# Eight-core cross-attention with a gated feed-forward part: the last two head groups in one stage, and row sums by transposes

## The diff under test

The last two groups become one stage. From group 6 on there are thirteen probability slots instead of four: four more lie in the place of the query weights, the rest in that of ctx. In stage 6 TensorE does the keys, the value tiles and all scores of group 7 first, with only the first value products of group 6; the other products of group 6 and most of its projection come after, among the products of group 7. Group 7 has an output weight buffer of its own (`wo7`), loaded in stage 6, and other banks of PSUM for its sums and products. Row sums are four 128x128 transposes of `csum` and a reduction on VectorE, instead of four matmuls with a column of ones. The orders of all engines change in the first part and in groups 0 to 5 as well; at the start wv is split before the statistics of x, and x is loaded after wv. `f_x1b` and other feed-forward buffers move to the place of the keys.

The diff, cut to its core (the orders of the groups 0 to 5 are left out):

```diff
+    def slot(i, at):
+        return [sb(f"pT_hi{i}", [P, QW], F32R, at=at), sb(f"pT_lo{i}", [P, QW], F32R)]
+
+    SLOT = 2 * QW * 4
+    pT += [slot(P_SLOTS + i, wq_at + i * SLOT) for i in range(4)]
+    pT += [slot(P_SLOTS + 4 + i, ctx_at + i * SLOT) for i in range(KT - P_SLOTS - 4)]
+    wo7, wo7_raw = split_buffer("last_wo", [P, GQ, DM])
...
+    def pv_bank(g):
+        return bank(6 if g < KVH - 1 else 5)
+
+    def sum_bank(g):
+        return bank(7 if g < KVH - 1 else 4)
+
+    def u_bank(g):
+        return bank(7 if g < KVH - 1 else 6)
+
+    def p_slot(g, kt):
+        return pT[kt % P_SLOTS if g < KVH - 2 else kt]
...
                 load_ctx(c, i)
-                if (c, i) == (0, 1):
-                    sp.dma_start(xin[:, :], x).then_inc(x_ld, 16)
             if c == 0:
                 sp.dma_start(biases[:, :], biases_d).then_inc(bias_ld, 16)
                 sp.dma_start(wv_raw[:, :, :], Wv[0]).then_inc(wv_ld, 16)
+                sp.dma_start(xin[:, :], x).then_inc(x_ld, 16)
             elif c == 1:
...
+                sp.dma_start(wo7_raw[:, :, :], Wo[KVH - 1]).then_inc(last_wo_ld, 16)
                 sp.dma_start(WbT[:, :, :], WbT_d).then_inc(ffn_ld, 16)
                 sp.dma_start(RAT[:, :, :], RAT_d).then_inc(ffn_ld, 16)
                 sp.dma_start(BT[:, :], BT_d).then_inc(ffn_ld, 16)
+                sp.wait_ge(s_mm, KT * KVH)
                 sp.dma_start(bb[:, :], b_base.partition_broadcast(P)).then_inc(bb_ld, 16)
-            if g + 1 < KVH:
+            if g + 2 < KVH:
                 sp.wait_ge(o_mm, g + 1)
                 sp.dma_start(wo_raw[:, :, :], Wo[g + 1]).then_inc(wo_ld, 16)
...
         def split_wo(g, i):
-            split(wo_raw, wo, wo_ld, wo_hi_s, wo_split, 2 * g + i, g, slice(2 * i, 2 * i + 2))
-
+            half = slice(2 * i, 2 * i + 2)
+            if g < KVH - 1:
+                split(wo_raw, wo, wo_ld, wo_hi_s, wo_split, 2 * g + i, g, half)
+            else:
+                split(wo7_raw, wo7, last_wo_ld, wo_hi_s, wo_split, 2 * g + i, 0, half)
...
+        split_wk(0)
+        scaled_bias()
+        split_wv(0)
         clear_score_tail()
-        split_wk(0)
         x_rstds()
-        split_wv(0)
-        scaled_bias()
-        split_wk(1)
         for i in range(0, 2):
             split_wq(1, i)
-
-        for g in range(KVH):
-            if g + 1 == KVH:
-                for i in range(0, 2):
-                    split_wo(g, i)
-                for kt in range(0, 13):
+        split_wk(1)
+
+        for g in range(KVH - 2):
+            if g % 2 == 0:
+                split_wo(g, 0)
+                for kt in range(0, 2):
                     p_lo(g, kt)
-            elif g % 2 == 0:
-                for i in range(0, 2):
-                    split_wo(g, i)
-                for kt in range(0, 13):
+                split_wo(g, 1)
+                for kt in range(2, 13):
                     p_lo(g, kt)
                 for i in range(0, 2):
                     split_wq(g + 2, i)
                 split_wk(g + 2)
                 split_wv(g // 2 + 1)
             else:
-                for i in range(0, 2):
-                    split_wo(g, i)
-                for kt in range(0, 12):
+                for kt in range(0, 6):
                     p_lo(g, kt)
+                split_wo(g, 0)
+                for kt in range(6, 8):
+                    p_lo(g, kt)
+                split_wq(g + 2, 0)
+                for kt in range(8, 13):
+                    p_lo(g, kt)
+                split_wo(g, 1)
+                split_wq(g + 2, 1)
                 split_wk(g + 2)
-                p_lo(g, 12)
-                for i in range(0, 2):
-                    split_wq(g + 2, i)
+
+        g = KVH - 2
+        for i in range(0, 2):
+            split_wo(g, i)
+        for kt in range(0, 13):
+            p_lo(g, kt)
+        split_wo(g + 1, 0)
+        for kt in range(0, 13):
+            p_lo(g + 1, kt)
+        split_wo(g + 1, 1)
...
         def p_hi(g, kt):
             n = keys_in(kt)
             act.wait_ge(ex_s, len(STEPS) * g + step_of(kt) + 1)
-            need(act, pv_mm, KT * g + max(0, kt - P_SLOTS + 1))
-            act.activation(pT[kt % P_SLOTS][0][0:n, :], sT[0:n, kt, :], ACT.Copy).then_inc(p_hi_s, 1)
+            if g < KVH - 2:
+                need(act, pv_mm, KT * g + max(0, kt - P_SLOTS + 1))
+            elif g == KVH - 1:
+                act.wait_ge(pv_mm, KT * (KVH - 2) + kt + 1)
+            elif kt < P_SLOTS:
+                act.wait_ge(pv_mm, KT * g)
+            elif kt < P_SLOTS + 4:
+                act.wait_ge(q_mm, KVH)
+            else:
+                act.wait_ge(k_mm, NCH * KVH)
+                act.wait_ge(v_mm, VU * KVH // 2)
+            act.activation(p_slot(g, kt)[0][0:n, :], sT[0:n, kt, :], ACT.Copy).then_inc(p_hi_s, 1)
...
+        for b in range(0, 2):
+            exp(g + 1, b)
+        for kt in range(0, 2):
+            p_hi(g + 1, kt)
+        exp(g + 1, 2)
+        for kt in range(2, 4):
+            p_hi(g + 1, kt)
+        exp(g + 1, 3)
+        p_hi(g + 1, 4)
+        inverse_rows(g)
+        exp(g + 1, 4)
+        for kt in range(5, 8):
+            p_hi(g + 1, kt)
+        o_hi(g)
+        exp(g + 1, 5)
+        for kt in range(8, 10):
+            p_hi(g + 1, kt)
+        exp(g + 1, 6)
+        p_hi(g + 1, 10)
+        exp(g + 1, 7)
+        for kt in range(11, 13):
+            p_hi(g + 1, kt)
+        inverse_rows(g + 1)
+        o_hi(g + 1)
...
-                dve.tensor_copy(bank(B_SUM), sT[:, 0, :]).then_inc(sm_s, 1)
+                if g < KVH - 1:
+                    need(dve, o_add, g)
+                else:
+                    dve.wait_ge(v_split, VU * KVH // 2)
+                dve.tensor_copy(sum_bank(g), sT[:, 0, :]).then_inc(sm_s, 1)
                 return
             dve.wait_ge(sm_s, KT * g + kt)
-            dve.tensor_tensor(bank(B_SUM) if kt < KT - 1 else csum[:, :], bank(B_SUM), sT[:, kt, :], ALU.add)\
+            if kt == KT - 1:
+                need(dve, rs_mm, g)
+            dve.tensor_tensor(sum_bank(g) if kt < KT - 1 else csum[:, :], sum_bank(g), sT[:, kt, :], ALU.add)\
                .then_inc(sm_s, 1)
 
         def row_inverse(g):
             dve.wait_ge(rs_mm, g + 1)
             need(dve, rb_mm, g)
-            dve.reciprocal(rinv[:, :], bank(B_RS, GQ)).then_inc(ri_s, 1)
+            dve.tensor_reduce(rsum[:, :], sum_bank(g).rearrange("p (h n) -> p h n", h=GQ), AX.X, ALU.add)\
+               .then_inc(rsum_s, 1)
+            dve.wait_ge(rsum_s, g + 1)
+            dve.reciprocal(rinv[:, :], rsum[:, :]).then_inc(ri_s, 1)
...
+        for u in range(5, 7):
+            v_lo((g + 1) // 2, u)
+        row_max(g + 1)
+        row_inverse(g)
+        for b in range(0, 3):
+            subtract_max(g + 1, b)
+        running_sum(g + 1, 0)
+        subtract_max(g + 1, 3)
+        running_sum(g + 1, 1)
+        subtract_max(g + 1, 4)
+        for kt in range(2, 4):
+            running_sum(g + 1, kt)
+        subtract_max(g + 1, 5)
+        running_sum(g + 1, 4)
+        normalise(g)
+        for kt in range(5, 7):
+            running_sum(g + 1, kt)
+        o_lo(g)
+        running_sum(g + 1, 7)
+        subtract_max(g + 1, 6)
+        for kt in range(8, 10):
+            running_sum(g + 1, kt)
+        subtract_max(g + 1, 7)
+        for kt in range(10, 13):
+            running_sum(g + 1, kt)
+        row_inverse(g + 1)
+        normalise(g + 1)
+        o_lo(g + 1)
+        accumulate(g)
+        accumulate(g + 1)
...
         def row_sums(g):
-            if g == 0:
-                pe.wait_ge(cst, 2)
             pe.wait_ge(sm_s, KT * (g + 1))
-            for h in range(GQ):
-                ins = nc.tensor.matmul(bank(B_RS)[:, h:h + 1], csum[:, h * TOK:(h + 1) * TOK], ones[:, :],
-                                       start=True, stop=True)
-            ins.then_inc(rs_mm, 1)
+            transposes([(sum_bank(g)[:, h * TOK:(h + 1) * TOK], csum[:, h * TOK:(h + 1) * TOK])
+                        for h in range(GQ)], rs_mm)
...
         keys(0, 0)
-        x_transposes()
         for kt in range(0, 2):
             value_tile(0, kt)
+        x_transposes()
...
+        g = KVH - 2
+        query(g + 1)
+        max_transposes(g)
+        query_transposes(g + 1)
+        max_spread(g)
+        for c in range(0, 2):
+            keys(g + 1, c)
+        scores(g + 1, 0)
+        keys(g + 1, 2)
+        for kt in range(1, 3):
+            scores(g + 1, kt)
+        keys(g + 1, 3)
+        for kt in range(8, 10):
+            value_tile((g + 1) // 2, kt)
+        for kt in range(3, 5):
+            scores(g + 1, kt)
+        for kt in range(10, 13):
+            value_tile((g + 1) // 2, kt)
+        for kt in range(5, 8):
+            scores(g + 1, kt)
+        values(g, 0)
+        for kt in range(8, 10):
+            scores(g + 1, kt)
+        row_sums(g)
+        for kt in range(10, 13):
+            scores(g + 1, kt)
+        for kt in range(1, 3):
```

(288 more changed lines are left out.)

292 lines of the change are left out of this document (127 added, 165 removed).

## What the kernel has to compute

```python
def layernorm(x): return (x - mean(x)) / sqrt(var(x) + 1e-5)      # over the 512 features

def xattn(query, kv):     # 32 query heads, 8 key/value heads (groups of 4), head size 128
    q = (query @ Wq + bq).reshape(B, L, 8, 4, 128)
    k, v = split(kv @ Wkv + bkv, 2, axis=-1)        # each (B, 1601, 8, 128)
    attn = softmax(einsum('blkgd,bmkd->bkglm', q, k) / sqrt(128), axis=-1)
    return einsum('bkglm,bmkd->blkgd', attn, v).reshape(B, L, 4096) @ Wo + bo

def ffn(x):               # base layer and two of 8 experts of rank 16
    p, i = top_k(softmax(x @ W_router.T), 2)
    combine = sum(one_hot(i, 8) * (p / sum(p))[..., None], axis=1)
    h = einsum('nd,erd->ner', x, A_stack) * combine[..., None]
    return x @ W_base.T + b_base + einsum('ner,eor->no', h, B_stack) * 2.0

x = x + tanh(g_xattn[0]) * xattn(layernorm(x), ctx_4096)    # x (4, 256, 512), ctx (4, 1601, 512)
x = x + tanh(g_ffn[0]) * ffn(layernorm(x))
```

## The kernel as it stood

| | |
|---|---|
| median of 3 runs (lowest to highest) | 422.54 us (421.22 to 422.89) |
| the profiled execution | 420.78 us |
| its span on the slowest core, and over the cores | 419.2 us, 417.3 to 419.2 us |
| busy: TensorE, weight loads, VectorE, ScalarE, GpSimd | 378.2, 324.4, 279.3, 227.5, 269.4 us |
| waits of TensorE named in the trace, largest | pT_lo 9.9, ctx_lo 9.0, oT_lo 6.4, xn of the feed-forward part 4.8 us |

### One profiled run, no edit

How to read it: one execution, slowest core, us unless ns; L and a number is a source line. 1 busy time by engine, 2 the same in 40 slices (tenths; PEclk the granted TensorE clock), 3 DMA queues, 4 the chain that set the end, 5 groups by cost and what they waited for, 6 DMA issues and landing times.

```text
span 419.2 us, 7187 instructions; the slowest of 8 cores (417.3 to 419.2 us)
## 1 busy us (share of the span) xinstructions
PE 378.2 (90%) x2043; PEld 324.4 (77%) x2043; DVE 279.3 (67%) x419; ACT 227.5 (54%) x384; POOL 269.4 (64%) x207
## 2 busy tenths in 40 slices
PE   2799999999999999999999999999999999917656
PEld 1699589879898798879987898789897998615433
DVE  1564758965883669957884579748865689587332
ACT  2363728843873348734964279627934478347300
POOL 3500775898877377899767378897775768069510
PEclk9999999999999999999999999999999999966968
DMA  7933021105100220123000501051001104120000
GB/s 182 312 148 104 23 102 27 50 2 202 25 2 2 101 102 25 51 88 117 25 2 0 202 25 40 13 181 46 2 1 42 59 3 144 45 90 1 1 0 27
DMA packets 7719, 27.38 MB, mean 65 GB/s; under 512 B 1152, under 2 KB 3200, under 8 KB 5504
## 3 DMA queue, kind: packets, MB, share of 16 engines
q1 hardware_dynamic: 7680, 26.92, 19.4%
HBM read 26.65 MB, written 0.26 MB: 64 GB/s over the span
## 4 chain that ended last, share of the span: by engine, by line
PE 78%; POOL 5%; issue 4%; DVE 4%; DMA 4%; ACT 3%; SPq 0%; DVEq 0%; ACTq 0%; POOLq 0%
PE psum L939 25%; PE psum L941 24%; PE psum L940 24%; PE psum L983 3%; DMA ctx_raw<-in_ctxT 2%; PE psum L1061 1%; DVE oT_lo L700 1%; DVE psum L696 1%; ACT oT_hi L445 1%; DMA wo_raw<-in_Wo 1%; POOL wq_lo L316 1%; POOL pT_lo L337 1%; DMA wk_raw<-in_Wk 1%; ACT pT_hi L461 1%; POOL wo_lo L316 1%
## 5 line engine op out<-in xcount | busy, mean ns | idle before, releaser
L337 POOL TENSOR_TENSOR pT_lo<-scoresT,pT_hi 128x512 fp32r<-128x512 f32 (+1 forms) x104 | 132.8, 1298 | 47.0 <-ACT pT_hi L461 47.0
L440 ACT ACTIVATE scoresT<-psum 128x512 f32<-128x512 f32 (+1 forms) x104 | 59.7, 594 | 41.5 <-PE psum L941 40.0
L662 DVE TENSOR_TENSOR running_max<-psum,running_max 128x512 f32<-128x512 f32 (+1 forms) x88 | 60.5, 687 | 27.3 <-ACT scoresT L440 23.5
L674 DVE TENSOR_TENSOR scoresT<-scoresT,psum 128x1024 f32<-128x1024 f32 (+1 forms) x64 | 63.1, 1013 | 7.2 <-PE psum L983 7.2
L685 DVE TENSOR_TENSOR psum<-psum,scoresT 128x512 f32<-128x512 f32 x88 | 61.2, 695 | 6.2 <-ACT scoresT L455 1.9
L461 ACT ACTIVATE pT_hi<-scoresT 128x512 fp32r<-128x512 f32 (+1 forms) x104 | 62.1, 624 | 5.6 <-PE psum L941 3.2
L455 ACT ACTIVATE scoresT<-scoresT 128x1024 f32<-128x1024 f32 (+1 forms) x64 | 57.1, 892 | 10.0 <-DVE scoresT L674 10.0
L939 PE MATMUL psum<-wv_hi,ctx_lo 128*128 128x256 f32 (+1 forms) x208 | 59.5, 286 | 1.1 <-POOL wv_lo L316 1.1
L940 PE MATMUL psum<-wv_lo,ctx_hi 128*128 128x256 f32 (+1 forms) x208 | 59.1, 284 | 0.0
L941 PE MATMUL psum<-wv_hi,ctx_hi 128*128 128x256 f32 (+1 forms) x208 | 59.0, 284 | 0.0
L939 PE MATMUL psum<-ctx_hi,wk_lo 128*128 128x402 f32 (+1 forms) x128 | 46.5, 363 | 9.0 <-DVE ctx_lo L622 9.0
(11 more groups left out here) (123 smaller groups left out, 732.2 us busy)
## 6 DMA issues: line engine op xcount, KB each, us to landing
wq_raw<-in_Wq SPq DMA_DIRECT2D x8, 1024.0 KB, 5.5
wo_raw<-in_Wo SPq DMA_DIRECT2D x8, 1024.0 KB, 5.1
wk_raw<-in_Wk SPq DMA_DIRECT2D x8, 256.0 KB, 2.6
wv_raw<-in_Wv SPq DMA_DIRECT2D x4, 512.0 KB, 3.6
ctx_raw<-in_ctxT SPq DMA_DIRECT2D x4, 402.0 KB, 11.3
WbT<-in_WbT SPq DMA_DIRECT2D x1, 1024.0 KB, 6.3
ctx_raw<-in_ctxT SPq DMA_DIRECT2D x4, 201.0 KB, 6.1
ctx_raw<-in_ctxT SPq DMA_DIRECT2D x2, 395.0 KB, 13.8
```

The lines of the kernel that those rows point to most:

```text
L337: pool.tensor_tensor(pT[kt % P_SLOTS][1][0:n, :], sT[0:n, kt, :], f32(pT[kt % P_SLOTS][0][0:n, :]), ALU.subtract).then_inc(p_lo_s, 1)
L440: act.activation(sT[0:n, kt, :], bank(kt % S_RING)[0:n, :], ACT.Copy).then_inc(s_ev, 1)
L662: dve.tensor_tensor(rmax[0:n, :], bank(kt % S_RING)[0:n, :], so_far, ALU.max).then_inc(mx_s, 1)
L674: dve.tensor_tensor(part, part, bank(B_M)[0:n, :].unsqueeze(1) .to_broadcast([n, len(STEPS[b]), QW]), ALU.subtract).then_inc(sub_s, 1)
```

## A guess before measuring

TensorE was taken to bound the kernel up to the last group, then the last softmax; 422.5 - 13.5 + 0.7 - 2.1 - 1.5 is 406.1 us, made 405.5 by a somewhat higher clock, range 399 to 412.

## Measured

Faster: a run takes 5.0% less time than it did.

The changed kernel takes 401.85 us in the median (399.98 us at best), the kernel before 422.72 us in the same comparison: a ratio of 0.9503, 95% interval 0.9422 to 0.9584. Of the four runs of each kernel one was in a slower state (442.71 and 443.69 us): the medians hold all four runs, the ratio only the other three. The time lies inside the range that was forecast, 3.65 us under the forecast itself.

A forecast was written before the change was run, and what follows sets the result against it.

The forecast's parts named there:

- The floor that GpSimd sets: Stage 6: GpSimd's thirteen pT_lo of group 6 end at 351.5 us at best, so group 7's last maximum comes at 356.5.
- The last stage: Group 7's softmax: last pT_lo at 379 to 380 us, 13.5 us earlier; group 6's products, about 11 us, fit into it.
- The head left over: At the end of the last stage: one head of group 6's projection stays, costing 0.7 us.
- The early load of the last weights: Last softmax: with wo already split, group 7's first pT_lo starts at 361.5 us; before, it started at 377.43.
- The clock: In the last part: a somewhat higher clock takes the forecast from 406.1 to 405.5 us.
- Row sums: Six TensorE-bound groups: transposes take 0.44 instead of 0.79 us of TensorE, 2.1 us less in all.
- The orders of groups 0 to 5: Groups 0 to 5: new order counted as nothing, plus or minus 3 us; losing 3.5 us per group would give 426.
- The start: First value tile: it waited for wv_lo behind the statistics of x; splitting wv first saves about 1.5 us.

## Afterwards

### Why the prediction was right, and where it missed

**The main cause** of the 20.9 us is the fused last stage. Put alone into the kernel before, it gave 407.15 us against 422.26, a ratio of 0.965 (0.962 to 0.968): 15.1 of the 20.9 us (14.5 by the trace of one core), without any of the other edits. It works as the prediction said. Stage 6 was bound by TensorE (39.63 us busy of 42.48), while in the last softmax TensorE was idle 13.95 of 34.0 us. Ten of group 6's thirteen value products and its whole projection moved behind the row maximum of group 7, from the first into the second (with four transposes, 46 matmul records): in the full change stage 6 got 11.85 us shorter, and the last stage, with these products in it, did not get longer but 2.7 us shorter.

**The floor that GpSimd sets: right in time, by luck in its steps.** The prediction said that GpSimd would hold the last maximum of group 7 back: group 7's score tiles land where group 6's are read from by the thirteen pT_lo, the low parts of its probabilities. On the core that it read it put this maximum at 356.5 us, 29.7 behind the row maximum of group 6 as it was before (326.8); measured on that core were 29.7 (350.6 behind 320.9). But two steps missed and cancelled. The pT_lo were to end 24.7 us behind that row maximum and the last maximum 5.0 us later; on core 0 they ended 27.9 us behind it, as GpSimd waited 3.1 us for ScalarE's high parts, and the last maximum came 1.7 us later. Nor is it shown that GpSimd set this time. TensorE was busy 29.71 of the stage's 30.63 us, and the last maximum ended 2.1 us behind the start of its last score matmul, against 2.2 before. TensorE leads the chain of waits in this stage until 341.5 us, and ScalarE's and GpSimd's work on the probabilities from then on: the two limits fall nearly together.

**The last stage, right in size, with a part of its reason mis-sized.** The forecast for the fused stage was 13.5 us less 0.7 for the head left over, 12.8, and 0.6 for the clock. Found were 14.5. The head left over cost nothing: its products ran at 373.96 us, and behind them TensorE still waited 2.1 us for oT_lo, the low part of group 7's result. The early load of the last weights, which the prediction named for the late pT_lo, is worth little by itself (in the kernel before, the thirteen pT_lo started at 376.17 us on core 0, 3.2 us later than with the early load): the kernel before with these weights loaded and split early took 420.26 us, 2.0 less (ratio 0.9956), 1.4 us of it in the last stage, since ScalarE's high parts were the next thing that GpSimd waited for.

**The clock, right only if the softmax was meant.** The forecast put a gain of 0.6 us into "the last part", and did not say where that begins. Behind the statistics of the attention result nothing was won: from there to the end it took 15.6 us before and 15.9 after. Where the clock did rise is the last softmax: the granted clock of that stretch was 0.75 before, where TensorE was idle 41% of it, and 0.94 with the fused stage alone, where it was idle 15%; TensorE's busy time for the same 289 matmul records of both stages fell from 59.68 to 56.20 us. That this is the clock is read from the single matmuls of the kernel before: 0.43 us each behind the idle stretch, at a granted clock of 0.50 (1.2 GHz), and 0.23 us at 1.00 (2.4 GHz). The Trainium skill says the same, in TensorE: Matmul & The Clock Gate, Part 1: a gate sets the array's clock by how busy the array has been. What the clock is worth in the time of the kernel shows on the cores of the kernel after: two had 1.00 in this stretch and took 29.7 us for it, the other six 0.94 or 0.95 and 31.0 to 31.3 us.

**Row sums, right.** Forecast were 2.1 us for six groups, by 0.44 instead of 0.79 us for each; with the matmuls put back into the changed kernel stages 0 to 5 took 268.18 instead of 265.96 us, 2.2 more. These 2.2 us are net of the reduction that VectorE does in their place. In the last stage, where that reduction is waited for, the transposes cost 0.3 us (31.25 against 30.98, core 0).

**The orders of groups 0 to 5, mis-sized.** The prediction counted them as nothing, plus or minus 3 us. They are worth 2.7 us: 270.87 before, 268.18 with the new orders and the old row sums. One wait has nearly this size: TensorE waited for oT_lo 2.9 us in six pieces in stages 0 to 5 before, 0.4 us after, and not at all with the new orders and the old row sums; more products stand now between a group's last value product and its projection. That this wait is the cause was not tested by itself.

**The start, wrong.** The prediction gave 1.5 us for splitting wv ahead of the statistics of x, as the first value tile waited for that split. Row maximum 0 came at 54.92 us, before at 54.95. The step failed because it looked at GpSimd's queue alone, and the gain was lost in two places. The first: the same edit loads x later. VectorE stood idle 3.98 us for the statistics of x, with the split of the third part of ctx behind them. That split then ran beside GpSimd's split of wv and took 2.69 instead of 0.58 us. TensorE waited 5.53 us for it, and on core 0 the first value tile came at 17.68 us, before at 16.53. The Trainium skill has this in SBUF — State Buffer, section Who interferes with whom: a VectorE instruction with two SBUF inputs contends with a GpSimd instruction that reads SBUF; the trace agrees, the 2.69 us end 0.4 us behind GpSimd's 2.34.

The second: with x loaded early again in the changed kernel the first value tile came 1.9 us earlier, and still nothing was won by row maximum 0. From 38 to 42 us TensorE was busy 1.86 us on core 0, where before the change it had been busy 3.93. It waited for the last ctx_lo, the low part of ctx, which stands on VectorE behind the filling of acc (the residual to which the projections are added). The new order splits wq just then on GpSimd, and the two VectorE instructions took 4.5 us together. On the two cores where that split began only behind the filling of acc they took 1.8 us, TensorE did not pause, and row maximum 0 came at 53.24 and 53.50 us, on the other six at 54.59 to 54.98; that is about the gain that was forecast, against 54.95 in the median of the cores before. One core of the run with x early and one of the run with row sums by matmuls show the same (52.53 and 53.19 us, each the earliest of its run by 1.3 us or more). Letting the filling of acc go behind the ctx_lo left it beside the split of wq, moved the wait to the running maximum (2.1 us) and won nothing. This is read from differences between cores; a kernel that keeps the split of wq apart from these two instructions was not run, so the cause of this second loss is not shown by an experiment.

**The sum.** On core 0, 19.2 us were won, 2.2 more than the 17.0 forecast: 2.7 by the orders, 1.1 in the fused stage (14.5 against 12.8 and 0.6), 0.1 in the row sums, less 1.5 at the start and 0.3 behind the last projection. That the miss at the start and the orders put at nothing partly cancel is luck.

### What to carry to other kernels

Where the last stage of a pipeline is a chain of other engines with TensorE idle, and the stage before is bound by TensorE, keep the operands of the last products and do these products in the idle stage: the time is won in the stage before, as long as the products fit (11.85 us won here, and nothing paid). Look for what comes free late when the stage shrinks (here the tiles that one group's scores share with the next), and take that as a floor beside the work that TensorE keeps; here the two fell nearly together. A wait that an early transfer removes is worth only what the next one in line leaves, 1.4 of 3.2 us here; at the start 1.9 us went the same way. When an order changes on GpSimd, look at which instructions of VectorE then run beside it: two of these cost 4.5 instead of 1.8 us here.

### What the hardware showed that was not expected

A VectorE subtraction of two tiles in SBUF (128x402) took 0.58 us alone and 2.69 us when it met GpSimd's 128x1024 subtraction of 2.34 us; the filling of acc took 0.74 us before and 2.90 us beside GpSimd's split of wq, and 0.75 us on two cores where that split began after it. Moving work into the idle stretch of TensorE also made the work already there quicker: 3.5 us less busy time for the same products with the fused stage alone.
